# A decoder layer on eight cores: keys projected ahead of queries, splits and turns moved between steps, gates spread after four half products

## Chip, cores, metric

Trainium2, all 8 cores of one chip, two sequences (200 tokens) of the batch on each core, no exchange between cores. The metric is the device time of the slowest core, in microseconds; the number quoted is the median of the runs.

## What is computed

```python
x = x + self_attention(layernorm(x), qkv_w, out_w, decay_alpha)   # 16 heads of 32, logits / sqrt(32) - alpha * |i - j|
x = x + cross_attention(layernorm(x), ctx, W_qkv, W_proj)         # ctx: 722 rows a sequence, softmax over them
x = x + mixture(layernorm(x), router_w, expert_w)                 # 16 experts of 512 x 512, the 6 best of each token
```

x is (16, 100, 512), ctx is (16, 722, 512), everything is float32. A core has 100 tokens times two sequences.

## The kernel before, in words

**Precision by halves.** Every large product is made from float16 halves: a float32 operand is split into a high part (ScalarE, line 659 for weights) and a low part (VectorE, line 893; for ctx GpSimd, line 576), and `product` (line 1274) adds hi x hi, hi x lo and lo x hi: 12 matmuls for a depth of 512. The weights come in pieces in the order of `PIECES` into four buffers `raw`; `load` on SyncE (line 466) asks for piece n when piece n - 4 is fully split, so the place of a split in VectorE's order also sets when a transfer starts.

**Orders written by hand.** Each engine has one list of instructions, in order; semaphores tie them. The front: layer norm, queries and keys (line 1302 on, banks 4 to 7 by turns), values, scores of self-attention in four halves m = 0..3 (`scores`, L1320), on VectorE `logits(m)` (L973 and the maximum L976) and `invert_sums(m)` (L982), on ScalarE `exponentials(m)` (L739), on GpSimd `scale_probs(m)` (L564), on TensorE `turn_probs(m)` (L1332), on ScalarE `turned_probs(m)` (L746), then `attend` (L1343). Between them stand fill points F1 to F10: units of the projection of ctx to keys ("K", u, half) and values ("V", b, c), made into banks 0 and 1 by turns; `evacuate(point)` empties the units of a point on ScalarE (k_hi L770, VA L776) and then on VectorE (k_lo L1032, VA L1037). A unit may only start when the unit two before it has been emptied.

**Cross-attention in units and steps.** A unit u = 0..7 is four heads of a sequence, a step c = 0..5 is 128 of the 722 context rows; (u, c) names a step. TensorE in a step: scores (L1533), scores for the maxima of the next unit (L1475), the turn of the attended values of the unit before (`turn_attended`, L1509, at c = 5), weighted values of three steps ago (L1501), and a part of a fill unit. `turn_max` (L1484) at c = 3 brings the four maxima of the next unit to one row. VectorE: `maximum` (L1124), `normalise` at c = 3, `evacuate`, `attended_again_lo` (L1141) at c = 5, and the low parts of the experts' weights by `SPLIT_LO_AT`. ScalarE: two exponentials (L848, L850), `attended_again_hi` (L832), high parts by `SPLIT_AT`. GpSimd: P_lo = P - P_hi (L612) in each step and `add_parts` (L606). M0 to M4 are the steps of the first maxima. The router of the first sequence (R, G) and the plain expert products of its tokens (E, 0 to 3) are fills in units 6 and 7, E 4 to 7 are in the tail.

**Tail.** Third norm and router of the second sequence (VectorE, L1051 to L1225), half products of experts 0 to 7 for its 100 tokens (48 matmuls each) into `HALF_BANKS`; after product 2 the gates are spread to all partitions by `spread_gates` (L1562) into four banks (`GATE_GROUPS`), which ScalarE empties (L873), and the tokens are turned (I1). VectorE multiplies each product by its gate (L1016) and GpSimd adds (L626). Then experts 8 to 15 for all 200 tokens into bank pairs (`EBANKS`); the fifth of them and later ones wait for VectorE's multiplication four before.

## Time and profile before

| | us |
|---|---|
| median of 3 runs | 246.34 (246.29 to 261.71) |
| the profiled execution | 245.45 |
| its span, slowest core (core 3) | 243.7 |
| spans of the eight cores | 239.9 to 243.7 |
| TensorE busy | 220.8 (91%) |
| VectorE busy | 174.2 (71%) |
| ScalarE busy | 153.3 (63%) |
| GpSimd busy | 136.0 (56%) |

The span runs from the first to the last instruction of a core; the execution's own time has 1.75 us around it. PE is TensorE, DVE VectorE, ACT ScalarE, POOL GpSimd, SP SyncE. Matmuls are pipelined, so their shown durations overlap; what a row says in brackets is how long the engine stood before it and what released it.

### The profile page before, as it was taken

The numbers are of one execution on the slowest core, as the hardware profiler recorded it, in microseconds if no ns is written. First come the engines' busy times: TensorE is split into PE (matmuls) and PEld (weight loads), VectorE is DVE, ScalarE is ACT, GpSimd is POOL, SyncE is SP. The second block draws the span as 40 slices with busy tenths as digits, with TensorE's granted clock in tenths as the row PEclk, the third lists the DMA queues.
The fourth block names the chain that finished last, engine by engine and source line by source line (L and its number), as shares of the span: only waits on it lengthen the run. The fifth ranks groups of instructions, "written<-read, shape, count | busy, mean of one in ns | idle before, by whom it ended". The sixth has DMA issues, their size and how long they took to land.

```text
span 243.7 us, 6556 instructions; the slowest of 8 cores (239.9 to 243.7 us)
## 1 busy us (share of the span) xinstructions
PE 220.8 (91%) x2625; PEld 169.5 (70%) x2625; DVE 174.2 (71%) x315; ACT 153.3 (63%) x375; POOL 136.0 (56%) x135
## 2 busy tenths in 40 slices
PE   7399898999999979998999877978699799999994
PEld 3297446555586656765666556968689799999993
DVE  1758898487656754679796885799533989899543
ACT  2759799997464345887998979569333396333000
POOL 5089934705054014666788755558689835503992
PEclk9979999999999999999999999799999999999999
DMA  6999893418906980849479920001589144650001
GB/s 185 282 280 305 309 297 113 172 26 282 170 15 111 132 207 3 127 173 231 73 193 176 352 85 3 3 3 8 96 273 382 77 143 143 239 175 4 0 3 67
DMA packets 11802, 36.03 MB, mean 148 GB/s; under 512 B 4018, under 2 KB 7858, under 8 KB 8826
## 3 DMA queue, kind: packets, MB, share of 16 engines
q1 hardware_dynamic: 11772, 35.62, 52.6%
q8 instruction: 21, 0.34, 0.5%
q14 instruction: 9, 0.07, 0.1%
HBM read 30.14 MB, written 0.42 MB: 125 GB/s over the span
## 4 chain that ended last, share of the span: by engine, by line
PE 60%; DVE 13%; ACT 9%; DMA 9%; POOL 3%; issue 3%; SPq 1%; ACTq 0%; DVEq 0%
PE psum L1274 48%; DMA raw<-xqkv_w 5%; DMA raw<-qkv_w 4%; DVE negm L1124 4%; PE psum L1475 3%; POOL P_lo L612 3%; PE psum L1533 2%; ACT probs L739 2%; ACT wx_hi L659 2%; PE psum L1501 2%; DVE ew_lo L893 2%; ACT P_hi L848 1%; ACT P L850 1%; DVE wqkv_lo L893 1%; PE psum L1484 1%
## 5 line engine op out<-in xcount | busy, mean ns | idle before, releaser
L612 POOL TENSOR_TENSOR P_lo<-P,P_hi 128x400 f16<-128x400 f32 (+1 forms) x48 | 52.0, 1092 | 39.1 <-ACT P L850 38.9
L1274 PE MATMUL psum<-nT_hi,ew_hi 128*128 128x100 f16 (+1 forms) x384 | 67.5, 223 | 0.2 <-ACT plain L764 0.2
L1274 PE MATMUL psum<-nT_hi,ew_lo 128*128 128x100 f16 (+1 forms) x384 | 67.7, 223 | 0.0
L1274 PE MATMUL psum<-nT_lo,ew_hi 128*128 128x100 f16 (+1 forms) x384 | 67.6, 223 | 0.0
L893 DVE SCALAR_TENSOR_TENSOR ew_lo<-raw,ew_hi 128x512 f16<-128x512 f32 x64 | 49.0, 809 | 0.8 <-ACT ew_hi L659 0.7
L659 ACT ACTIVATE ew_hi<-raw 128x512 f16<-128x512 f32 x64 | 37.1, 633 | 11.2 <-DMA raw<-expert_w 10.4
L1274 PEld LDWEIGHTS psum<-nT_hi,ew_hi 128*128 128x128 f16 x384 | 37.9, 99 | 0.5 <-ACT plain L764 0.4
L1274 PEld LDWEIGHTS psum<-nT_lo,ew_hi 128*128 128x128 f16 x384 | 37.9, 99 | 0.1
L1274 PEld LDWEIGHTS psum<-nT_hi,ew_lo 128*128 128x128 f16 x384 | 37.9, 99 | 0.0
L626 POOL TENSOR_TENSOR acc<-acc,tmp 128x400 f32<-128x400 f32 (+1 forms) x15 | 24.3, 1623 | 20.5 <-DVE tmp L1016 18.8
L1124 DVE TENSOR_REDUCE negm<-psum 100x1 f16<-100x722 f32 x32 | 28.9, 907 | 8.9 <-PE psum L1475 8.6
L848 ACT ACTIVATE P_hi<-psum 128x400 f16<-128x400 f32 (+1 forms) x48 | 24.3, 506 | 12.2 <-PE psum L1533 11.6
L850 ACT ACTIVATE P<-psum 128x400 f32<-128x400 f32 (+1 forms) x48 | 24.3, 506 | 0.0
L576 POOL TENSOR_TENSOR ctx_lo<-raw,ctx_hi 128x722 f16<-128x722 f32 x8 | 12.3, 1562 | 18.2 <-ACT ctx_hi L659 18.2
L1274 PE MATMUL psum<-ctx_hi,wx_hi 128*128 128x361 f16 x64 | 20.3, 317 | 1.4 <-DVE k_lo L1032 0.8
L1274 PE MATMUL psum<-ctx_hi,wx_lo 128*128 128x361 f16 x64 | 20.3, 317 | 0.0
L1274 PE MATMUL psum<-ctx_lo,wx_hi 128*128 128x361 f16 x64 | 20.2, 316 | 0.0
L1475 PE MATMUL psum<-KS,QS 96*100 96x361 f16 x64 | 15.9, 330 | 2.9 <-DVE negm L1124 2.9
L1274 PE MATMUL psum<-wx_hi,ctx_hi 128*128 128x512 f16 (+1 forms) x48 | 18.2, 379 | 0.0
L1274 PE MATMUL psum<-wx_lo,ctx_hi 128*128 128x512 f16 (+1 forms) x48 | 18.2, 379 | 0.0
L1274 PE MATMUL psum<-wx_hi,ctx_lo 128*128 128x512 f16 (+1 forms) x48 | 18.2, 379 | 0.0
L1501 PE MATMUL psum<-VA,P_hi 128*128 128x65 f16 (+1 forms) x192 | 17.3, 192 | 0.8 <-POOL P_lo L612 0.7
(165 smaller groups left out, 506.6 us busy)
## 6 DMA issues: line engine op xcount, KB each, us to landing
raw<-expert_w SPq DMA_DIRECT2D x16, 1024.0 KB, 7.3
raw<-xqkv_w SPq DMA_DIRECT2D x3, 1024.0 KB, 9.1
raw<-ctx SPq DMA_DIRECT2D x4, 722.0 KB, 9.5
KS<-k_hi SPq DMA_DIRECT2D x16, 180.5 KB, 4.7
raw<-qkv_w SPq DMA_DIRECT2D x2, 1024.0 KB, 11.8
KS<-k_lo SPq DMA_DIRECT2D x8, 180.5 KB, 5.8
raw<-qkv_w SPq DMA_DIRECT2D x2, 512.0 KB, 6.7
raw<-out_w SPq DMA_DIRECT2D x1, 1024.0 KB, 6.2
```

The costliest lines, as they stand in the source:

```text
L576: pool.tensor_tensor(lo[:, kd, :], raw_of(piece)[:, kd, :], hi[:, kd, :], ALU.subtract).then_inc(split_lo_pool, 1)
L612: pool.tensor_tensor(P_lo[r][0:m, 0:HB * T], P32[n % len(P32)][0:m, :], P_hi[r][0:m, 0:HB * T], ALU.subtract).then_inc(p_los, 1)
L626: pool.tensor_tensor(a, a, t, ALU.add).then_inc(e_add, 1)
L659: last = act.activation(split_of(piece)[0][:, kd, :], raw_of(piece)[:, kd, :], ACT.Copy, scale=weight_scale(piece))
L739: last = act.activation(pr, pr, ACT.Exp, bias=sm_max[b][:, h:h + 1], accum_out=sm_sum[b][:, h:h + 1])
L848: act.activation(P_hi[r][0:m, 0:HB * T], bank(4 + n % 2, m, HB * T), ACT.Exp, scale=SCALE)
L850: act.activation(P32[n % len(P32)][0:m, :], bank(4 + n % 2, m, HB * T), ACT.Exp, scale=SCALE).then_inc(p_exp, 1)
L893: dve.scalar_tensor_tensor(out=lo[:, kd, :], in0=raw_of(piece)[:, kd, :], scalar=weight_scale(piece), in1=hi[:, kd, :], op0=ALU.mult, op1= ...
L1124: dve.tensor_reduce(negm[:, h:h + 1], psum[0:T, bk:bk + 2, 0:SH], AX.XY, ALU.max, negate=True).then_inc(max_rd, 1)
L1274: mm = pe.matmul(dst, a, b, start=(n == 0), stop=(n == 3 * KD - 1), skip_group_check=parts > 1)
L1475: mm = pe.matmul(bank(max_bank(h) + i, T, SH), QS[0:SROWS, j, f, tokens(b)], KS[u // 2 % 2][0:SROWS, j, u % 2, SH * i:SH * i + SH], start= ...
L1501: pe.matmul(psum[:, 6 + u % 2, o:o + VW], P_hi[r][0:m, q], VA[b][0:m, c, h, :], start=(c == 0 and j == 0), stop=False, skip_group_check=True)
```

## The change

1. Front. The pieces of qkv_w come in the order keys, queries, values. TensorE makes the four keys' products first; banks of the queries' products wait for both halves of the keys' evacuation (ScalarE and VectorE). ScalarE: four `keys_out`, `queries_out(0)`, split of the values' piece, three `queries_out`. VectorE: `keys_out` (each followed by a wait for ScalarE's half), then the split of the values' piece; the split of xqkv keys stands between `logits(0)` and `v_out(1)`, F1's evacuation between `logits(2)` and `logits(3)`. ScalarE evacuates F1 ahead of the split of xqkv values.
2. The values' unit ("V", 0, 5) gets a point of its own, F11; on ScalarE and VectorE the second half of the wp split goes ahead of its evacuation.
3. Low parts of experts 4 to 7 move to other steps, as the table `_lo` below gives them; at c = 4 they go ahead of the evacuation.
4. From unit 5 on the turn of attended values is issued after the fills of step 5, and its evacuation is at c = 0 of the next unit (for the last, after the loop).
5. Tail. `HALF_BANKS` is (2, 3, 4, 5, 7, 6, 2, 3), gates are spread after half product 3 instead of 2, into banks 7, 6, the free fill bank, and behind the half product in bank 5; VectorE waits for all gates before it multiplies product 3.

```diff
-PIECES = [("qkv", 0, KD), ("qkv", 1, KD), ("qkv", 2, KD), ...
+PIECES = [("qkv", 1, KD), ("qkv", 0, KD), ("qkv", 2, KD), ...
...
-        ("F9", [("K", 2, 1)]), ("F10", [("K", 3, 0), ("K", 3, 1), ("V", 0, 5)])):
+        ("F9", [("K", 2, 1)]), ("F10", [("K", 3, 0), ("K", 3, 1)]),
+        ("F11", [("V", 0, 5)])):
...
-    _lo = {4: ((4, 4), (4, 4), (4, 5), (5, 2)), 5: ((5, 4), (5, 5), (6, 1), (6, 2)), 6: ((6, 4), (6, 5), (6, 5), (7, 1)),
-           7: ((7, 2), (7, 4), (7, 4), (7, 5))}.get(_unit, ((_unit, 2), (_unit, 4), (_unit, 4), (_unit + 1, 1)))
+    _lo = {4: ((4, 4), (4, 5), (5, 4), (5, 4)), 5: ((5, 4), (6, 4), (6, 5), (6, 5)), 6: ((6, 5), (7, 0), (7, 1), (7, 2)),
+           7: ((7, 3), (7, 4), (7, 4), (7, 5))}.get(_unit, ((_unit, 2), (_unit, 4), (_unit, 4), (_unit + 1, 1)))
...
-HALF_BANKS = (2, 3, 4, 7, 6, 5, 2, 3)
+HALF_BANKS = (2, 3, 4, 5, 7, 6, 2, 3)
...
-GATE_GROUPS = ((7, 0, range(0, 5)), (6, 0, range(5, 10)), (5, 0, range(10, 15)), (FILL_NO["R", 1] % 2, 0, range(15, E)))
+GATE_GROUPS = ((7, 0, range(0, 5)), (6, 0, range(5, 10)), (FILL_NO["R", 1] % 2, 0, range(10, 15)),
+               (HALF_BANKS[3], KD * T, range(15, E)))
...
+        def turn_step(u):
+            return NC if u > KD else NC - 1
...
             act.wait_ge(qkb_ld, 16)
-            qk_out(0)
-            qk_out(1)
-            qk_out(2)
-            split_piece("qkv", 2)
-            qk_out(3)
             act.wait_ge(kbd_set, 1)
-            qk_out(4)
-            qk_out(5)
-            qk_out(6)
-            qk_out(7)
+            for f in range(KD):
+                keys_out(f)
+            queries_out(0)
+            split_piece("qkv", 2)
+            for f in range(1, KD):
+                queries_out(f)
...
             exponentials(1)
+            evacuate("F1")
             split_piece("xqkv", 2)
-            evacuate("F1")
...
             split_half("wp", 0, 1)
+            evacuate("F11")
...
-                if c == 5 and u > 0:
+                if c == turn_step(u) and u > 0:
                     attended_again_hi(u - 1)
+                if c == 0 and turn_step(u - 1) == NC:
+                    attended_again_hi(u - 2)
...
-            split_piece("qkv", 1)
-            split_piece("qkv", 2)
+            split_piece("qkv", 0)
...
-            keys_out(4)
-            keys_out(5)
-            keys_out(6)
-            keys_out(7)
+            for f in range(KD):
+                keys_out(f)
+                dve.wait_ge(k_ev, f + 1)
+            split_piece("qkv", 2)
             dve.wait_ge(rows_ld, 16)
             v_out(0)
             dve.wait_ge(decay_set, H)
             logits(0)
+            split_piece("xqkv", 1)
+            v_out(1)
             logits(1)
-            v_out(1)
-            split_piece("xqkv", 1)
             invert_sums(0)
             logits(2)
+            evacuate("F1")
             logits(3)
             invert_sums(1)
-            evacuate("F1")
             split_piece("xqkv", 2)
...
+                if c == HB:
+                    split_low_parts((u, c))
                 evacuate((u, c))
...
+                if e == 3:
+                    dve.wait_ge(gate_ev, len(GATE_GROUPS))
                 dve.wait_ge(half_mm, e + 1)
...
-                need(pe, qk_ev, min(i - 3, KD))
-                w, f = i // KD, slice(i % KD * P, i % KD * P + P)
+                need(pe, k_ev, i - 3)
+                need(pe, k_ev2, i - 3)
+                w, f = 1 - i // KD, slice(i % KD * P, i % KD * P + P)
...
-                if c == 5 and u > 0:
+                if c == turn_step(u) and u > 0:
                     turn_attended(u - 1)
                 if n >= PV_LAG:
                     weighted_values(n - PV_LAG)
                 fill((u, c))
+                if c == NC - 1 and turn_step(u) == NC:
+                    turn_attended(u - 1)
...
-                if e == 3:
+                if e == 4:
                     spread_gates()
                     fill("tail6")
```

## Rows read from the trace of the kernel before

**Rows 1.** The list of cores: span and mean granted clock.

```profile
core 3: 243.7 us, clock 0.986
```

**Rows 2.** The chain that ended last, in time: start, duration (us), what.

```profile
16.97 11.32 DMA raw<-xqkv_w
...
28.31 2.19 ACT wx_hi L659 x4
...
30.50 5.78 ACT probs L739 x32
...
174.44 2.13 PE psum L1274 x48
...
196.49 43.58 PE psum L1274 x624
```

**Rows 3.** TensorE's timeline: start, duration (us), operation, [idle before it, releaser].

```profile
25.36 0.89 PE L1320 MATMUL psum<-kbd,qT 128*100 128x400 f32 x2 [0.83 <-DVE kbd L953]
...
86.72 0.34 PE L1484 MATMUL psum<-ident,negm 100*1 100x100 f16 x4 [1.48 <-DVE negm L1124]
...
111.45 0.51 PE L1475 MATMUL psum<-KS,QS 96*100 96x361 f16 x2 [0.81 <-DVE negm L1124]
...
150.44 0.18 PE L1274 MATMUL psum<-rT_hi,nT_hi 128*100 128x16 f16 x1 [0.58 <-DVE nT_lo L1042]
...
151.98 0.83 PE L1475 MATMUL psum<-KS,QS 96*100 96x361 f16 x2 [0.65 <-DVE negm L1124]
...
160.48 0.34 PE L1484 MATMUL psum<-ident,negm 100*1 100x100 f16 x4 [1.60 <-DVE negm L1124]
...
194.54 0.22 PE L1562 MATMUL psum<-ident,gate_hi 100*128 100x100 f16 x1 [1.25 <-DVE gate_lo L1225]
```

**Rows 4.** Core 3 by windows: PE, PEld, DVE, ACT, POOL busy, granted clock, DMA.

```profile
152.00:154.00 2.00, 2.00 (x23) 1.75 (x24) 1.16 (x3) 0.98 (x3) 1.60 (x2) 0.51 0.00 0
...
154.00:156.00 2.00, 2.00 (x31) 1.91 (x30) 1.18 (x7) 0.49 (x2) 0.00 (x0) 0.64 0.00 0
```

**Rows 5.** Timelines of VectorE, ScalarE and GpSimd, 29 to 45 us.

```profile
29.97 0.99 DVE L976 TENSOR_REDUCE sm_max<-probs 100x8 f32<-100x800 f32 x1
...
31.50 2.48 DVE L893 SCALAR_TENSOR_TENSOR wx_lo<-raw,wx_hi 128x512 f16<-128x512 f32 x4
...
37.81 0.19 DVE L982 RECIPROCAL sm_sum<-sm_sum 100x8 f32<-100x8 f32 x1
...
39.79 3.40 DVE L893 SCALAR_TENSOR_TENSOR wx_lo<-raw,wx_hi 128x512 f16<-128x512 f32 x4
...
43.12 0.90 ACT L746 ACTIVATE pT<-psum 100x400 f32<-100x400 f32 x2
...
38.08 1.52 POOL L564 TENSOR_TENSOR probs<-probs,sm_sum 100x800 f32<-100x800 f32 x1 [2.38 <-DVE sm_sum L982]
```

**Rows 6.** VectorE's timeline around the first maxima and in unit 1.

```profile
80.97 0.69 DVE L1037 SCALAR_TENSOR_TENSOR VA<-psum,VA 82x512 f16<-82x512 f32 x1 [2.19 <-ACT VA L776]
...
81.58 1.28 DVE L893 SCALAR_TENSOR_TENSOR wop_lo<-raw,wop_hi 128x512 f16<-128x512 f32 x2
...
107.88 0.54 DVE L1032 SCALAR_TENSOR_TENSOR k_lo<-psum,k_hi 128x361 f16<-128x361 f32 x1 [1.64 <-ACT k_hi L770]
...
108.33 2.07 DVE L893 SCALAR_TENSOR_TENSOR ew_lo<-raw,ew_hi 128x512 f16<-128x512 f32 x2
```

**Rows 7.** Timelines of GpSimd and VectorE, unit 7 and the tail.

```profile
165.40 5.93 POOL L612 TENSOR_TENSOR P_lo<-P,P_hi 128x400 f16<-128x400 f32 x4 [0.75 <-ACT P L850]
...
172.16 1.84 POOL L612 TENSOR_TENSOR P_lo<-P,P_hi 128x400 f16<-128x400 f32 x2
...
165.03 1.88 DVE L893 SCALAR_TENSOR_TENSOR ew_lo<-raw,ew_hi 128x512 f16<-128x512 f32 x3
...
169.28 2.60 DVE L893 SCALAR_TENSOR_TENSOR ew_lo<-raw,ew_hi 128x512 f16<-128x512 f32 x2
...
222.06 0.98 DVE L1016 TENSOR_TENSOR tmp<-psum,gateB 128x800 f32<-128x800 f32 x1
```

More of the change, by code:

```diff
@@ L53 @@
 IDLE_PRODUCTS = 5
-PIECES = [("qkv", 0, KD), ("qkv", 1, KD), ("qkv", 2, KD), ("ctx0", 0, KD // 2), ("ctx0", 1, KD // 2), ("xqkv", 1, KD),
+PIECES = [("qkv", 1, KD), ("qkv", 0, KD), ("qkv", 2, KD), ("ctx0", 0, KD // 2), ("ctx0", 1, KD // 2), ("xqkv", 1, KD),
           ("xqkv", 2, KD), ("wo", 0, KD), ("xqkv", 0, KD), ("ctx1", 0, KD // 2), ("expert", 0, KD), ("ctx1", 1, KD // 2),
@@ L470, in _ @@
             first, halves = raw_of(0), (slice(0, KD // 2), slice(KD // 2, KD))
-            sp.dma_start(first[:, halves[0], :], qkv_w[0][:, halves[0], :]).then_inc(first_ld, 16)
+            sp.dma_start(first[:, halves[0], :], qkv_w[1][:, halves[0], :]).then_inc(first_ld, 16)
             sp.dma_start(ident[:], ident_in).then_inc(ident_ld, 16)
-            sp.dma_start(first[:, halves[1], :], qkv_w[0][:, halves[1], :]).then_inc(raw_ld[0], 16)
+            sp.dma_start(first[:, halves[1], :], qkv_w[1][:, halves[1], :]).then_inc(raw_ld[0], 16)
             sp.dma_start(decay_row[:], decay).then_inc(decay_ld, 16)
@@ L693, in _ @@
             for kd in range(KD // 2):
-                split(chunks_of(PIECE["qkv", 0])[kd])
+                split(chunks_of(PIECE["qkv", 1])[kd])
             for b in range(LB):
@@ L697, in _ @@
             for kd in range(KD // 2, KD):
-                split(chunks_of(PIECE["qkv", 0])[kd])
+                split(chunks_of(PIECE["qkv", 1])[kd])
             act.wait_ge(sp_dve, 1)
@@ L861, in _ @@
                     gate_exp(0)
+            attended_again_hi(NU - 2)
             attended_again_hi(NU - 1)
@@ L927, in _ @@
             for kd in range(KD // 2):
-                split(chunks_of(PIECE["qkv", 0])[kd])
+                split(chunks_of(PIECE["qkv", 1])[kd])
             for b in range(LB):
@@ L935, in _ @@
             for kd in range(KD // 2, KD):
-                split(chunks_of(PIECE["qkv", 0])[kd])
+                split(chunks_of(PIECE["qkv", 1])[kd])
             dve.wait_ge(sp_act, 1)
@@ L942, in _, with keys_out @@
                                      op0=ALU.max, op1=ALU.add).then_inc(sp_dve, 1)
-            split_piece("qkv", 1)
-            split_piece("qkv", 2)
+            split_piece("qkv", 0)
             dve.wait_ge(qkb_ld, 16)
             dve.wait_ge(kbd_set, 1)
-            def keys_out(i):
-                dve.wait_ge(qk_mm, i + 1)
+            def keys_out(f):
+                dve.wait_ge(qk_mm, f + 1)
                 for j in range(HB // 2, HB):
                     r = slice(HD * j, HD * j + HD)
-                    last = dve.tensor_scalar(kbd[r, i - KD, :, j, :],
-                                             psum[r, 4 + i % 4, 0:NTK].rearrange("p (b t) -> p b t", b=LB), 1.0 / WS,
-                                             qkb_col[r, i:i + 1], ALU.mult, ALU.add)
+                    last = dve.tensor_scalar(kbd[r, f, :, j, :], psum[r, 4 + f, 0:NTK].rearrange("p (b t) -> p b t", b=LB),
+                                             1.0 / WS, qkb_col[r, KD + f:KD + f + 1], ALU.mult, ALU.add)
                 last.then_inc(k_ev2, 1)
@@ L1119, in _ @@
             split_half("wp", 0, 1)
+            evacuate("F11")
             def maximum(h):
@@ L1162, in largest_logits, with split_low_parts @@
                 chain(dve.tensor_tensor(mask[:, b, :], rep[:, b, 0:E], lg_b, ALU.not_equal))
+            def split_low_parts(step):
+                for chunk in SPLIT_LO_AT.get(step, []):
+                    split(chunk)
             def router_softmax(b):
@@ L1198, in _ @@
                     normalise(u - 1)
+                if c == HB:
+                    split_low_parts((u, c))
                 evacuate((u, c))
-                if c == 5 and u > 0:
+                if c == turn_step(u) and u > 0:
                     attended_again_lo(u - 1)
-                for chunk in SPLIT_LO_AT.get((u, c), []):
-                    split(chunk)
+                if c == 0 and turn_step(u - 1) == NC:
+                    attended_again_lo(u - 2)
+                if c != HB:
+                    split_low_parts((u, c))
                 if (u, c) == STD_AT:
@@ L1213, in _ @@
                     residual_with_router(0)
+            attended_again_lo(NU - 2)
             normalise(NU - 1)
@@ L1462, in _ @@
             fill("F10")
+            fill("F11")
             def scores_for_max(h):
@@ L1538, in _ @@
                     scores_for_max((u + 1) * HB + c)
-                if c == 5 and u > 0:
+                if c == turn_step(u) and u > 0:
                     turn_attended(u - 1)
@@ L1572, in _ @@
                 for k, (gate_bank, _, _) in enumerate(GATE_GROUPS):
-                    if e >= 3 and gate_bank == bk:
+                    if e >= 4 and gate_bank == bk:
                         pe.wait_ge(gate_ev, k + 1)
```

19 lines of the change are left out of this document (9 added, 10 removed).

## Prediction

> **What bounds the kernel now.** I read the views in this order. The list of cores first: the metric is the slowest core, core 3, with a span of 243.7 us [rows 1]. Then the chain that ended last, in order of time: from 16.97 to 28.31 us it is the transfer of the keys' part of xqkv_w, then ScalarE without a gap (splitting that piece, 16 exponentials with their accumulator reads, the next piece), then TensorE nearly to the end: the last link is 43.58 us of 624 products [rows 2]. Then TensorE's timeline for its stalls, because where TensorE closes the chain only its stalls (and its clock) can be won back. The reader is to see the seven that the change can touch: 0.83, 1.48, 0.81, 0.58, 0.65, 1.60 and 1.25 us, together 7.2 us, every one ended by VectorE [rows 3]. Last the windows by clock: from 152 us on the granted clock is 0.51 and then 0.64, that is the 1.2 GHz level for (0.49 x 2 + 0.36 x 2) / 0.5 = 3.4 us, which costs 1.7 us [rows 4].
>
> **Front: keys ahead of queries, and a new order on VectorE.** Three effects.
> (1) Scores. They now wait only for the queries' evacuation by ScalarE; VectorE's eight small key evacuations run earlier, beside the queries' products. TensorE's 0.83 us at 25.36 goes [rows 3], so VectorE has the first logits about 0.9 us sooner. But this is off the path: everything behind waits for the transfer that lands at 28.3 [rows 2]. It is released by the split of the second qkv piece, which sits where it did, so I cost this gain at 0 (ends: -0.9 if something unseen passes it on, 0).
> (2) Second logits. VectorE now splits xqkv keys before v_out(1) and logits(1). The first high part is there at 28.31 + 2.19/4 = 28.9; four low parts take 2.5 to 2.6 (2.48 before) [rows 5], v_out 0.6, logits with its maximum 2.0 (twice 0.99): ready at 34.1 to 34.2. Before, this maximum was ready at 30.96 (29.97 + 0.99) [rows 5]. ScalarE ends its first eight exponentials at 30.50 + 5.78/2 = 33.4 [rows 2], so its second eight start 0.8 late, say 0.9 with the hand-over. ScalarE has no gap from there to the turned probabilities that attend(0) needs (43.12 + 0.90 = 44.02 [rows 5], attend(0) starts at 44.07): moving F1's evacuation ahead of the xqkv-values split changes their order, not their sum. So attend(0) is at least 0.9 late.
> (3) Third reciprocal. logits(3) now stands behind F1's evacuation, which waits for ScalarE's exponentials (33.4 + 0.9 + 2.9 = 37.2), two k_hi (0.4 each on ScalarE) and two k_lo. These end at 38.6; logits(3) takes 2.0, invert_sums(1) 0.2: 40.8, where it was 37.81 + 0.19 = 38.0 before [rows 5]. GpSimd then scales for 1.52 [rows 5], and the values' split starts on VectorE in the same moment. In the trace such a meeting cost: four splits took 3.40 beside GpSimd, 2.48 without [rows 5]. I give GpSimd 0.5 for it. Turned probabilities can start on TensorE at 42.8; they take 0.7, F3 1.85: 45.4 against 44.07, so +1.4. TensorE has no stall from 44.07 to 86.72 (no row of its timeline there names one), so the delay stays. The F1 fill itself moves up from 34.13 to about 32.3, but the turn it feeds does not. Ends of (2) and (3): 0 and +1.9 (GpSimd held by two splits); I take +1.4, the sum of the rows.
> A rule of the Trainium skill bears on this (SBUF — State Buffer, "SBUF: two separate sides"): VectorE with two SBUF inputs and GpSimd take a port pair in turns, each for a whole instruction. By that rule the scaling waits out one split at most, 0.6 to 0.7 us, and (3) would be +1.5; the rows agree with waits of about that size.
>
> **The clock behind it.** In this order TensorE ends F2 at about 40.0 (K00's low part at 38.1, product 1.9) and has nothing until 42.8: 2.8 us, after another 1.1 us of waiting shortly before. The longest waits after which the clock stayed up are 1.48 and 1.60 us, with dense products around them; it fell at 152 after 0.58 and 0.65 us around the router's narrow products [rows 3, 4]. Bounds: 0, and +1.7 (half of 3.4 us). 2.8 us is beyond every wait that left the clock up, so I take +1.7. This is the weakest term.
>
> **F11: values' evacuation behind the second half of wp.** VectorE waits 2.19 us before VA and then has two splits to do, 1.28 us, before the first maximum [rows 6]. In the wait they are free (ScalarE waits 2.1 us for the same product). Everything to the turn at 86.72 is VectorE's: three maxima, a k_lo, a maximum. The turn comes 1.2 earlier, and TensorE's products end at 85.24, so of its 1.48 stall 0.25 remains. Ends 0 and -1.48; I take -1.2.
>
> **Low parts ahead of the evacuation at c = 4.** In unit 1 k_lo is followed by two splits in 2.07 us [rows 6], then by the maximum that TensorE misses by 0.81 at 111.45 [rows 3]. Their high parts are ready before that step, and VectorE idles 1.64 us before k_lo [rows 6], so both splits fit ahead. Ends 0 and -0.81; I take -0.8. In units 2 to 4 nothing is evacuated at c = 4 and no stall is touched; the wait for unit 5's first maximum hangs on the split at (4,5), which keeps a chunk: 0.
>
> **Units 5 and 6: low parts and turns moved.** Splits leave (5,2), (5,5), (6,1), (6,2), and the low part of the turn leaves (5,5). After nT_lo VectorE had attT_lo and a split (0.8 together) before the maximum that ends TensorE's 0.65 stall; then the split at (6,2), some 0.6 (three took 1.88 [rows 7]), stands before the router's softmax, and that before the maximum that ends the 1.60 stall [rows 3]. Walked through with the same durations, the turn of unit 7's maxima comes at 159.3 instead of 160.48 if the clock still falls at 152, at 158.1 if it doesn't: -1.2 or -2.4. The waits that led into the fall shrink from 1.23 to 0.6 us, so I lean to the second and take -2.0 (ends -1.0, -2.6). The turns now stand behind products on TensorE; they wait for nothing that was not late anyway: 0.
>
> **Unit 7.** What left arrives here: from (6,5) on VectorE has ten splits instead of seven. GpSimd closes this stretch: four P_lo in 5.93, 1.48 each, where two alone took 1.84, 0.92 each [rows 7]. TensorE's last products wait for it. The first four are already slowed; two more become so, 2 x 0.5, less what idles: +0.5 (ends 0, and 3 x 0.65 = +1.9).
>
> **Tail: gates behind four halves.** TensorE does half 3 (2.13 us [rows 2]) instead of waiting 1.25 for gate_lo [rows 3], so it is 1.25 ahead. VectorE isn't: its splits of expert 8 fill its time until the I1 turn, and it goes on without a gap to the multiplication at 222.06, done 223.04 [rows 7]. TensorE's fifth full expert needs it and started at 196.49 + 5 x 2.13 + 4 x 4.12 = 223.6 (4.12 = (43.58 - 5 x 2.13)/8 [rows 2]). It can gain only 0.5 of the 1.25. Ends 0, -1.25; I take -0.5. The new bank map makes no bank late; the wait for all gates before product 3 on VectorE is over long before.
>
> **Sum.** +1.4 + 1.7 - 1.2 - 0.8 - 2.0 + 0.5 - 0.5 = -0.9 us. The profiled execution took 245.45 us (243.7 plus 1.75 around it), so it would take 244.5; the median of the runs shown, 246.34, lies 0.9 above it, so I predict 245.4. TensorE would get back 5 us of stalls in the units and lose 3 of them in the front.
>
> **Rivals.**
> A: the clock stays up in the front (chance 0.25). For it: the wait has dense products on either side, and 1.60 us did nothing. Then -2.6: 243.7.
> B, slower (0.20): VectorE, not GpSimd, chokes at (6,5) to (7,2). Five splits now stand between the residual (done 164.9) and the gateT copy, whose bank TensorE's expert 3 needs at 168.1. At 0.65 each the copy ends at 168.7, which GpSimd's own lateness (1.2 us) hides. But two splits beside GpSimd took 2.60, 1.3 each [rows 7]: then it ends at 171.9, 3.8 late, 2.6 behind the slack, 2.1 more than I charged: +1.2, 247.5. From about 1.1 us a split the sum is above zero. Against it: three splits at 165.03 beside GpSimd's P_lo took 1.88, 0.63 each [rows 7].
> C (0.12): the front costs nothing, because ScalarE's chain has slack that the profile hides, and the clock holds everywhere: -1.2 - 0.8 - 2.4 - 0.5 = -4.9, 241.4.
> My forecast has 0.43; in it is also that some moved parts simply don't matter.
>
> **Range and chances.** 8 in 10: 242.6 to 248.0; it leaves out most of C and the far end of B. A measurement of this kernel tells about 2% (4.9 us) from no change. Faster by more: half of C and a little of A, 0.08. Slower by more: the end of B, 0.04. Within: 0.88.
>
> **What would show it.** Right: scores start near 24.4; attend(0) (L1343) at 45.4 or later, with a TensorE wait of 2 to 3 us before the second turn (L1332) near 42.8, and a granted clock near 0.5 after it; the L1484 turn after the wp splits 1.2 closer to attend(0); no 0.81 us wait in unit 2; no 0.5 clock near 150; L1562 without a wait; a new wait of 0.7 before the fifth full expert. The prediction is wrong if attend(0) is not later than before, if the distance from the first to the last L1484 does not shrink, or if the last products wait for VectorE.

## The result and the profile after

The changed kernel took 248.36 us (median of 6 runs, 247.80 to 266.63); the kernel before took 246.26 beside it (median of 6). The ratio is 1.0078, with a 95% interval of 1.0043 to 1.0113: 1.1 to 2.8 us slower. The forecast was 245.4, with 248.0 as its upper end; the measured time lies above that end, and the change went the other way than forecast. (In some executions the cores of one die run at a lower clock and the time is 15 us or more longer; the ratios here leave these out, the medians contain them.)

The list of cores of the changed kernel; core 3 is again the slowest [rows 1]:

```profile
core 3: 246.9 us, clock 0.970
```

I follow both kernels by the starts of five instructions on all eight cores: attend(0), the turns of the first, seventh and eighth unit's maxima (L1484 before), and the first product that spreads the gates (L1562 before). Ahead of them stands the landing of xqkv_w's keys, taken as the start of ScalarE's split of it. Means over the cores, in us; in brackets the number of cores that show the 1.2 GHz level there:

| | before | after |
|---|---|---|
| landing | 27.8 | 29.6 |
| landing to attend(0) | 15.8 (0) | 18.8 (3) |
| to the first turn | 42.6 | 41.5 |
| to the seventh turn | 59.5 | 58.9 |
| to the eighth turn | 13.4 (7) | 10.9 (0) |
| to the gates' spreading | 33.9 (2) | 37.3 (5) |
| to the end | 49.2 | 48.3 |
| span, mean of the cores | 242.2 | 245.4 |

The rows of this table add up: +1.8 +3.1 -1.1 -0.6 -2.5 +3.4 -0.9 = +3.2. Without the landing it is +1.4, which lies inside the 1.1 to 2.8 of the timed runs. The front and the stretch from unit 7 to the gates lose, the three stretches between them gain. TensorE's timeline of core 3 after the change (start, duration, operation, [idle before it, releaser]), against [rows 3]:

```profile
41.89 0.33 PE L1292 MATMUL psum<-ctx_hi,wx_hi 128*128 128x361 f16 x1 [1.33 <-DVE k_lo L1038]
...
46.28 0.89 PE L1351 MATMUL psum<-ident,probs 100*100 100x100 f32 x8 [2.38 <-POOL probs L570]
...
92.01 0.34 PE L1504 MATMUL psum<-ident,negm 100*1 100x100 f16 x4 [0.28 <-DVE negm L1131]
...
153.63 0.31 PE L1529 MATMUL psum<-ident,att 100*128 100x100 f32 x1 [1.10 <-POOL att L612]
161.83 0.34 PE L1504 MATMUL psum<-ident,negm 100*1 100x100 f16 x4 [0.21 <-DVE negm L1131]
...
171.02 0.27 PE L1292 MATMUL psum<-nT_hi,ew_hi 128*128 128x100 f16 x1 [1.60 <-DVE gateT L1060]
...
177.26 0.20 PE L1521 MATMUL psum<-VA,P_hi 82*128 82x65 f16 x1 [0.90 <-POOL P_lo L618]
...
226.52 0.26 PE L1292 MATMUL psum<-nT_hi,ew_hi 128*128 128x200 f16 x1 [1.16 <-DVE tmp L1022]
```

The reader is to see that what was to go did go: 1.48 is now 0.28, 1.60 is 0.21, and no wait stands at the scores, at unit 2's maximum, at the clock's old place or at the gates. But five others stand, 2.38, 1.10, 1.60, 0.90 and 1.16, 7.1 us together, four of them where nothing stood (the 0.90 was 0.51), and GpSimd or VectorE ends every one. Two were forecast, 2.38 (as 2 to 3 us) and 1.16 (as 0.7). Two waits of the front have grown as well: 1.33 ahead of F2 was 0.82, and 1.02 ahead of F1 was 0.59. The scores start at 26.9 on this core, not near 24.4: in this execution the whole front stands later. The windows of core 3 (columns as in [rows 4]) show the clock, which no longer falls at 152:

```profile
47.80:51.20 3.40, 3.40 (x36) 2.05 (x38) 1.78 (x4) 3.40 (x18) 2.06 (x3) 0.50 0.00 0
152.00:158.00 6.00, 4.86 (x86) 4.06 (x85) 4.15 (x9) 5.69 (x14) 5.08 (x5) 1.00 0.01 3
170.60:174.10 3.50, 3.08 (x42) 3.08 (x43) 3.47 (x9) 1.32 (x4) 2.76 (x3) 0.51 0.18 5
```

0.50 and 0.51 are the 1.2 GHz level: once in the front, once behind the wait of 1.60.

**The front.** Timelines of VectorE and GpSimd on core 3, against [rows 5]:

```profile
31.29 4.06 DVE L901 SCALAR_TENSOR_TENSOR wx_lo<-raw,wx_hi 128x512 f16<-128x512 f32 x4 [0.81 <-ACT wx_hi L665]
...
36.88 0.99 DVE L982 TENSOR_REDUCE sm_max<-probs 100x8 f32<-100x800 f32 x1
```

```profile
27.04 6.56 POOL L582 TENSOR_TENSOR ctx_lo<-raw,ctx_hi 128x722 f16<-128x722 f32 x4 [2.63 <-ACT ctx_hi L665]
...
44.38 1.86 POOL L570 TENSOR_TENSOR probs<-probs,sm_sum 100x800 f32<-100x800 f32 x1 [4.80 <-DVE sm_sum L988]
```

The four low parts took 4.06, where [rows 5] have 2.48 for the same four. Before the change they started at 31.50, behind GpSimd's low parts of ctx; now they stand in the middle of them. So the second maximum is ready 7.2 us behind the landing (before: 2.6) and ScalarE waits for it:

```profile
37.90 0.38 ACT L743 ACTIVATE probs<-probs,sm_max 100x100 f32<-100x100 f32 x1 [2.19 <-DVE sm_max L982]
```

**Unit 7.** The same engines of core 3, against [rows 7]:

```profile
166.21 1.88 DVE L901 SCALAR_TENSOR_TENSOR ew_lo<-raw,ew_hi 128x512 f16<-128x512 f32 x3
...
168.19 2.61 DVE L901 SCALAR_TENSOR_TENSOR ew_lo<-raw,ew_hi 128x512 f16<-128x512 f32 x2
170.72 0.24 DVE L1060 COPY gateT<-psum 16x100 f32<-16x100 f32 x1
```

```profile
166.61 6.34 POOL L618 TENSOR_TENSOR P_lo<-P,P_hi 128x400 f16<-128x400 f32 x4 [0.60 <-ACT P L855]
```

Three splits take 0.63 each, as before the change; two more at 1.3 each stand right ahead of the copy of gateT, for whose bank TensorE's E3 waits. That is rival B's mechanism, with its slow price for two of the five splits.

### The profile page after: what moved, and what is told of

Its sections match the earlier page's. It is cut to its first block, busy times and chain, and to the rows that moved or that the text cites. A ratio compares the mean times of both kernels' runs of the same rounds, so it can differ in the third digit from the quotient of the medians.

```text
span 246.9 us, 6563 instructions; the slowest of 8 cores (243.9 to 246.9 us)
## 1 busy us (share of the span) xinstructions
PE 223.8 (91%) x2625; PEld 171.1 (69%) x2625; DVE 176.3 (71%) x315; ACT 153.3 (62%) x375; POOL 138.5 (56%) x135
## 4 chain that ended last, share of the span: by engine, by line
PE 47%; DVE 17%; DMA 12%; POOL 10%; issue 7%; ACT 4%; SPq 1%; POOLq 1%; ACTq 0%; DVEq 0%
PE psum L1292 36%; DVE ew_lo L901 7%; POOL acc L632 6%; DMA raw<-qkv_w 5%; DMA raw<-xqkv_w 5%; PE psum L1495 3%; DVE negm L1131 2%; PE psum L1553 2%; DMA raw<-expert_w 2%; DVE wx_lo L901 2%; PE psum L1521 1%; POOL att L612 1%; POOL probs L570 1%; DVE tmp L1022 1%; ACT P_hi L853 1%
## 5 line engine op out<-in xcount | busy, mean ns | idle before, releaser
L618 POOL TENSOR_TENSOR P_lo<-P,P_hi 128x400 f16<-128x400 f32 (+1 forms) x48 | 52.0, 1092 | 35.4 <-ACT P L855 35.2
L901 DVE SCALAR_TENSOR_TENSOR ew_lo<-raw,ew_hi 128x512 f16<-128x512 f32 x64 | 48.1, 799 | 2.1 <-ACT ew_hi L665 2.0
L632 POOL TENSOR_TENSOR acc<-acc,tmp 128x400 f32<-128x400 f32 (+1 forms) x15 | 24.4, 1624 | 20.5 <-DVE tmp L1022 18.8
L582 POOL TENSOR_TENSOR ctx_lo<-raw,ctx_hi 128x722 f16<-128x722 f32 x8 | 12.7, 1617 | 22.0 <-ACT ctx_hi L665 22.0
L1292 PE MATMUL psum<-ctx_hi,wx_lo 128*128 128x361 f16 x64 | 20.9, 326 | 0.0
L1292 PE MATMUL psum<-ctx_lo,wx_hi 128*128 128x361 f16 x64 | 20.7, 323 | 0.0
L1521 PE MATMUL psum<-VA,P_hi 128*128 128x65 f16 (+1 forms) x192 | 17.5, 192 | 1.0 <-POOL P_lo L618 1.0
L1292 PE MATMUL psum<-wx_hi,ctx_hi 128*128 128x512 f16 (+1 forms) x48 | 18.2, 379 | 0.0
L1292 PE MATMUL psum<-wx_hi,ctx_lo 128*128 128x512 f16 (+1 forms) x48 | 18.2, 379 | 0.0
L1292 PE MATMUL psum<-wx_lo,ctx_hi 128*128 128x512 f16 (+1 forms) x48 | 18.2, 379 | 0.0
L1553 PEld LDWEIGHTS psum<-QS,KS 97*128 97x128 f16 (+1 forms) x192 | 13.1, 102 | 6.0
## 6 DMA issues: line engine op xcount, KB each, us to landing
raw<-ctx SPq DMA_DIRECT2D x4, 722.0 KB, 11.1
```

Source lines behind the costliest of these rows:

```text
L582: pool.tensor_tensor(lo[:, kd, :], raw_of(piece)[:, kd, :], hi[:, kd, :], ALU.subtract).then_inc(split_lo_pool, 1)
L618: pool.tensor_tensor(P_lo[r][0:m, 0:HB * T], P32[n % len(P32)][0:m, :], P_hi[r][0:m, 0:HB * T], ALU.subtract).then_inc(p_los, 1)
L632: pool.tensor_tensor(a, a, t, ALU.add).then_inc(e_add, 1)
L901: dve.scalar_tensor_tensor(out=lo[:, kd, :], in0=raw_of(piece)[:, kd, :], scalar=weight_scale(piece), in1=hi[:, kd, :], op0=ALU.mult, op1= ...
L1292: mm = pe.matmul(dst, a, b, start=(n == 0), stop=(n == 3 * KD - 1), skip_group_check=parts > 1)
L1521: pe.matmul(psum[:, 6 + u % 2, o:o + VW], P_hi[r][0:m, q], VA[b][0:m, c, h, :], start=(c == 0 and j == 0), stop=False, skip_group_check=True)
```

## The experiments

The first four separate the parts. Their ratios have wide intervals, so the parts are told apart by the stretches of one profile each, and the times only say whether they contradict. All the stretches below are read as in the table above; "held" and "fell" are cores without and with the 1.2 GHz level between 30 and 50 us.

**e_front**: before with part 1 alone. **e_keys**: of part 1 only the order of keys and queries; these hunks of the change's diff are left out:

```diff
             exponentials(1)
-            evacuate("F1")
             split_piece("xqkv", 2)
+            evacuate("F1")
...
             logits(0)
-            split_piece("xqkv", 1)
-            v_out(1)
             logits(1)
+            v_out(1)
+            split_piece("xqkv", 1)
             invert_sums(0)
             logits(2)
-            evacuate("F1")
             logits(3)
             invert_sums(1)
+            evacuate("F1")
```

> The kernel before with part 1 alone (keys first, and the front's new order on ScalarE and VectorE). In the two profiled executions so far the split of xqkv_w's keys starts at 27.8 us in the mean of the eight cores before and at 29.7 after, and from there to attend(0) it is 15.8 us before and 18.3 after (19.7 on the three cores whose clock falls there). Theory 1, the order itself brings the transfer later: 29.7 here too, attend(0) 4.4 to 6 later than before, and with the half-clock stretch at 152 us of before still there the kernel takes 250.5 to 251. Theory 2, the landing is a matter of the execution: 27.8 here, attend(0) 2.5 to 4 later, 249 to 250. Rival as predicted, +1.4 and +1.7 for the clock: 247.8 to 249.4. From attend(0) to the first turn of maxima 42.6 by all of them, as F11 isn't in it.

> The kernel before with keys projected first and nothing else: the first two logits, v_out(1), the split of xqkv keys and F1's evacuation stand in the order of before on VectorE, and F1 behind the split of xqkv values on ScalarE. Theory 1 (the order of keys and queries brings the transfer later): landing 29.7 in the mean, attend(0) 1.9 later, 248.2. Theory 2 (the loss is VectorE's new order alone, the landing is chance): landing 27.8, distance to attend(0) 15.8, no wait over 1 us of TensorE before the second turn of probabilities, no half clock near 46 us, 246.3 within 0.5. Rival: keys first gains, scores about 0.9 sooner and the transfer with them: 245.4.

e_front: ratio 1.0162 (0.9948 to 1.0375, so the times alone don't tell it from no change), landing at 28.0, landing to attend(0) 18.6 to 20.4 held, 20.0 to 21.1 on the five cores that fell, 42.7 to the first turn. e_keys: ratio 0.9983 (0.9931 to 1.0035), landing 28.8, 15.6 to 15.9 on seven cores, 17.2 on one that fell. So the order of keys and queries alone gives 0.15 us where the clock holds (15.61 for 15.76), and the loss is VectorE's and ScalarE's new order. One core fell, though, and took 17.2; the same is seen on one core of e_best and of e_best2 below, which have this front too: 3 cores of 24. With the front of before it is 3 of 48, one in e_warm7 and two in e_notail. "The landing is a matter of the execution" is borne out: over all 16 profiles its mean of eight cores lies between 27.8 and 30.3, 29.1 with keys first (10 profiles) and 28.7 with queries first (6). Of the +1.8 in the table up to about 0.4 may belong to the change; these runs can't tell.

**e_rest**: part 1 undone, the rest as changed. **e_oldlow**: as changed, with the table of low parts of before.

```diff
-    _lo = {4: ((4, 4), (4, 5), (5, 4), (5, 4)), 5: ((5, 4), (6, 4), (6, 5), (6, 5)), 6: ((6, 5), (7, 0), (7, 1), (7, 2)),
-           7: ((7, 3), (7, 4), (7, 4), (7, 5))}
+    _lo = {4: ((4, 4), (4, 4), (4, 5), (5, 2)), 5: ((5, 4), (5, 5), (6, 1), (6, 2)), 6: ((6, 4), (6, 5), (6, 5), (7, 1)),
+           7: ((7, 2), (7, 4), (7, 4), (7, 5))}
```

> The changed kernel with part 1 undone (parts 2 to 5 on the front of before). If the front is what lost: 246.3 - 1.2 (F11) - 0.6 (low parts ahead of the evacuation in unit 1) - 2.0 to -2.6 (units 5 and 6) + 1.7 to 2.3 (unit 7) - 0.6 (tail) = 243 to 244, and the turn of unit 7's maxima comes 4 us earlier than before. Rival, the later parts lose too because unit 7 costs more (gateT wait 1.6, P_lo waits 0.9, the clock falling in some cores): 245.5 to 246.5, no difference. In it E3's fill should wait 1.6 for gateT as in the changed kernel.

> The changed kernel with the table of low parts of before (all else as changed). Theory: the ten splits from (6,5) on are what makes E3's fill wait 1.60 for gateT and starves GpSimd's P_lo; with seven of them the gateT wait is under 0.3, from the turn of unit 7's maxima to the spreading of the gates it is 2 us shorter than the 36.6 of the changed kernel, and from the turn of unit 6's maxima to that of unit 7's it is longer than 10.9 (11.8 to 12.5, since splits stand at (6,1) and (6,2) again): in sum 1 us faster than the changed kernel, 247.3. Rival: the two cancel, 248.3; second rival: the clock falls again at 152, 249.

e_rest: ratio 0.9894 (0.9729 to 1.0060); 41.4, 58.9 and 10.9 as in the changed kernel, then 37.4 to the spreading (35.6 to 36.0 on three cores that held the clock, 36.8 to 40.8 on those that fell) and the wait of 1.60 for gateT. The two longest, 39.6 and 40.8, are in part something else: TensorE stands there twice with no releaser in the profile, 2.8 us on core 2 and 2.9 on core 6 (the first of the two on core 6):

```profile
181.38 0.20 PE L1296 MATMUL psum<-nT_hi,ew_hi 128*128 128x100 f16 x1 [1.67 <-issue]
```

The gains of the units are there without part 1, and part 1 is what turns them into a loss. The times of this run alone don't show it (its interval contains 1); e_t1, e_warm7 and e_notail below share these parts and lie at 0.989 to 0.990 with intervals below 1, about 1% faster than before. e_oldlow: ratio 1.0103 (1.0013 to 1.0193). No wait for gateT, and 35.2 instead of 37.3 to the spreading; but 12.9 instead of 10.9 ahead of it. Its rival, "the two cancel", was right: the table moves two microseconds from one stretch into the next. On cores that hold the clock the trade is 1.8 against 1.2 (12.7 and 34.5, for 10.9 and the 35.6 of e_rest), so the new table would win 0.6 there; more falls of the clock in unit 7 (5 cores for 4, and most of them twice as long) take that back. The times don't tell the two kernels apart.

**e_split**, **e_f1**: keys first, and one half of the new order each: the split of xqkv keys ahead of v_out(1) and logits(1), or F1's evacuation ahead of the split of xqkv values (ScalarE) and of logits(3) (VectorE).

> Keys first, and of VectorE's new order only this: the split of xqkv keys stands ahead of v_out(1) and logits(1); F1's evacuation is where it was. From the landing of xqkv keys to attend(0) it was 15.6 us with keys first alone, and 18.0 to 18.7 (20.0 with the clock fallen) with the whole new order. Theory: these four low parts meet GpSimd's low parts of ctx, which were hidden behind logits(0), logits(1) and v_out(1) before, and the two hold each other up: four splits in 4.1 to 4.6 us instead of 2.5, the second maximum 2.2 to 2.7 late for ScalarE, distance 18.0 or more on nearly every core, TensorE waiting over 1 us for V or for the second scaled probabilities. Rival, as predicted: 2.5 us for the splits, 0.9 late, distance 16.5.

> Keys first, and of the new order only this: F1's evacuation ahead of the split of xqkv values on ScalarE and ahead of logits(3) on VectorE. As predicted, the third reciprocal comes later by k_lo and its wait for ScalarE, and the split of values starts with the scaling: distance from landing to attend(0) 16.0 to 17.0 instead of 15.6. Theory that the splits beside ctx are the whole loss: 15.6 within 0.2. Rival, F1's order is the main loss: 17.5 or more, with TensorE waiting 2 us or more for the second scaled probabilities.

e_split: 254.03 us in its one run, on a core whose transfer landed at 32.6; four low parts in 3.7 to 5.0 us on seven cores, second maximum 6.7 to 8.2 behind the landing, distance 17.4 and 18.1 held, 19.1 to 21.0 on six that fell. TensorE's wait sits at F2 (core 3):

```profile
41.54 0.33 PE L1270 MATMUL psum<-ctx_hi,wx_hi 128*128 128x361 f16 x1 [3.41 <-DVE k_lo L1028]
```

e_f1: 17.5 to 19.7 on six cores, all of which fell (two cores of this profile ran at the low clock from 24 us on and are left out). Less the 1.5 us that a fall costs in the front (e_warm, below) that is an estimate of 16.0 to 18.2, 16.7 to 17.0 on four of the six: about +1.1 against before, near the prediction's figure, and the theory that F1's place costs nothing falls. On core 4 the wait is at the second turn:

```profile
42.29 0.89 PE L1329 MATMUL psum<-ident,probs 100*100 100x100 f32 x8 [2.56 <-POOL probs L564]
```

Its three times, all near 267, can't be compared. So each half alone opens a gap of 2.6 to 3.4 us on TensorE. Together they don't cost the sum: attend(0) comes 10.7 us behind the end of the second maximum on the two cores that held the clock in e_split, and 11.1 with the whole order, so F1's place adds 0.4 to a maximum that is late already.

**e_noctx**: as changed, but GpSimd writes zeros in place of two of ctx's low parts (that part of the computation is left out).

```diff
                 hi, lo = split_of(piece)
+                if piece == PIECE["ctx0", 1]:
+                    pool.memset(lo[:, kd, :], 0.0).then_inc(split_lo_pool, 1)
+                    return
                 pool.tensor_tensor(lo[:, kd, :], raw_of(piece)[:, kd, :], hi[:, kd, :],
```

> The changed kernel, but GpSimd writes zeros (a memset) in place of the low parts of the second half of the first sequence's ctx; those two low parts are left out of the computation. So VectorE's four low parts of xqkv keys, ahead of v_out(1), no longer stand beside subtractions on GpSimd. Theory: the missing 1.4 us of the front is this meeting. Then the four splits take 2.5 to 3.0 instead of 3.7 to 5.7, the second maximum is ready 5.6 to 6.0 behind the landing instead of 6.7 to 8.9, and attend(0) comes 16.7 to 17.3 behind the landing where the clock holds (17.8 to 18.7 in the changed kernel), 18.2 to 18.8 where it falls: the +1.4 that was predicted. Rival: the splits still take 4 us and the distance stays at 18.5; then something else slows them (the transfer of the next piece, the shared buffer).

Timelines of GpSimd and VectorE of this kernel, core 1:

```profile
24.85 3.08 POOL L585 TENSOR_TENSOR ctx_lo<-raw,ctx_hi 128x722 f16<-128x722 f32 x2 [0.46 <-ACT ctx_hi L668]
27.86 1.35 POOL L583 MEMSET ctx_lo<- 128x722 f16 x2
```

```profile
28.86 2.50 DVE L904 SCALAR_TENSOR_TENSOR wx_lo<-raw,wx_hi 128x512 f16<-128x512 f32 x4 [0.17 <-ACT wx_hi L668]
```

2.50 on six cores, 2.49 on two, with a memset still running beside the first split; the second maximum 5.7 behind the landing (6.4 and 6.6 on two cores whose scores were late); distance 16.8 to 17.7 held. On five cores it is 16.78 to 16.80: +1.0 against before. The prediction's order of work, with its four splits at 2.5, is here, at +1.0 where it said +1.4. Here, in the changed kernel and in e_warm attend(0) comes 11.1 us behind the end of the second maximum on every one of the 19 cores that held the clock; what differs is when that maximum ends. On four of the changed kernel's five such cores it ends 6.8 to 7.5 behind the landing, and these other 1.2 to 1.8 us are the meeting of two engines' subtractions. The fifth, core 1, is another case. Its splits took 2.48, but the scores were late, so VectorE began them 1.7 us behind the landing:

```profile
28.94 0.99 DVE L979 SCALAR_TENSOR_TENSOR probs<-psum,decay_bias 100x800 f32<-100x800 f32 x1 [0.65 <-PE psum L1339]
...
30.87 2.48 DVE L901 SCALAR_TENSOR_TENSOR wx_lo<-raw,wx_hi 128x512 f16<-128x512 f32 x4
```

Its 17.8 matches the 17.5 and 17.7 of the two late cores of e_noctx. The time of e_noctx's one run was 247.21.

**e_warm**: as changed, with 12 products into a free bank while TensorE waits ahead of the second turn. **e_warm7**: e_rest with the same kind of product in unit 7.

```diff
             fill("F2")
+            filled(pe, ("K", 0, 1))
+            keep_warm(fill_bank(("K", 1, 1)), wx[1][0], 12)
             turn_probs(1)
...
+                if (u, c) == (NU - 1, HB - 1):
+                    keep_warm(3, wop_hi, 8)
                 fill((u, c))
...
             for n in range(NSTEP - PV_LAG, NSTEP):
+                if n > NSTEP - PV_LAG:
+                    keep_warm(3, wop_hi, 3)
                 weighted_values(n)
```

> The changed kernel with 12 products of 400 columns into a free bank, whose result nothing reads, while TensorE waits ahead of the second turn of probabilities. They prove what the clock alone costs there. Theory: with the wait filled the granted clock stays at 2.4 GHz between 40 and 52 us on all eight cores, and the distance from landing to attend(0) is 17.8 to 18.7 on all of them, where it is 19.4 to 20.2 on cores that fell: 1.4 us. Rival: the fall has another cause (it comes in the same place in some cores), or the idle products take TensorE longer than the wait and the distance stays at 20.

> Parts 2 to 5 on the front of before, plus idle products of 400 columns into a free bank, whose result nothing reads: 8 ahead of E3's fill at (7,3), where TensorE waits 1.6 us for gateT, and 3 ahead of each of the last two weighted values. Theory: the clock falls at 163 to 173 because of the waits in unit 7, so no core falls there, and from the turn of unit 7's maxima to the spreading of the gates it is 35.6 to 36.0 on all cores (mean 37.3 without the idle products); ratio to before 0.980 to 0.986. Rival: it falls all the same, as it did when the gateT wait was 0.25, because the narrow products of this unit and not the waits lead to it; mean 37 and ratio 0.99. A third: idle products lengthen the stretch by their own time, 0.5 to 1.

e_warm: no core falls behind that wait, and the distance is 17.4 to 18.6 on seven cores (mean 18.2, for 19.7 on the three that fell in the changed kernel), 19.1 on one that fell earlier, at 37.4, and was back at 41. The idle products fill the wait (core 7):

```profile
43.46 2.19 PE L1312 MATMUL psum<-wx_hi 128*128 128x400 f16 x12
46.01 0.89 PE L1351 MATMUL psum<-ident,probs 100*100 100x100 f32 x8 [0.36 <-POOL probs L570]
```

```profile
40.00:52.00 12.00, 10.31 (x92) 6.00 (x90) 8.96 (x14) 11.84 (x49) 6.55 (x5) 1.00 0.20 62
```

Time of its one run 249.03, with a landing of 30.3: the landing hides what the clock gave back. e_warm7: no core falls in unit 7 (5 of 8 in e_rest), eighth turn to spreading 35.6 to 36.6, mean 35.8 instead of 37.4; ratio 0.9888 (0.9823 to 0.9953), which the times don't tell from e_rest's. Of the 1.5 us between the two means only about 0.9 is the clock: the waits without a releaser come to 0.8 us in the mean of e_rest and 0.1 here. In both places filling the wait kept the clock up. A fall costs about 1.5 us in the front; in unit 7, less the waits without a releaser, it costs 1.2 to 1.5 on the four cores of e_rest that were low for 3.4 us, and 2.2 on core 6, which was low for 6.8 us.

**e_t1**: e_rest with two low parts of expert 6 behind the copy of gateT.

```diff
-    6: ((6, 5), (7, 0), (7, 1), (7, 2))
+    6: ((6, 5), (7, 0), (7, 3), (7, 3))
```

> Parts 2 to 5 on the front of before, as the run without part 1, with one difference: two low parts of expert 6 move from (7,1) and (7,2) to (7,3), behind the copy of gateT. Theory (two splits beside GpSimd's P_lo hold the copy up, and the wait of 1.60 is what lets the clock fall at 163 to 172): E3's fill waits under 0.3 for gateT, no core falls there, and from the turn of unit 7's maxima to the spreading of the gates it is 34.3 to 35.0 on all cores instead of 35.6 to 40.8; ratio to before 0.980 to 0.987. Rival 1: the two splits beside P_lo only move, GpSimd's P_lo is then the bound and the stretch stays at 35.6. Rival 2: the clock falls anyway, in as many cores: then the copy wasn't its cause, 0.989.

Ratio 0.9899 (0.9835 to 0.9962). The wait for gateT is 0.25, yet the stretch is 36.5 (six cores fell) and 36.0 and 36.5 on the two that held. My theory falls. The first rival holds, GpSimd is the bound: TensorE now waits for it, on core 2

```profile
169.00 0.30 PE L1532 MATMUL psum<-ident,att 100*128 100x100 f32 x1 [0.67 <-POOL att L612]
169.90 0.20 PE L1524 MATMUL psum<-VA,P_hi 128*128 128x65 f16 x1 [0.38 <-POOL P_lo L618]
171.24 0.20 PE L1524 MATMUL psum<-VA,P_hi 82*128 82x65 f16 x1 [0.96 <-POOL P_lo L618]
```

The second rival holds too: as many cores fall as before, six for five, without the wait for gateT. So that wait is not the only thing there that can let the clock fall; e_warm7 filled it and the waits behind it.

**e_tail**: before with part 5 alone. **e_notail**: e_rest without part 5.

> The kernel before with part 5 alone. As predicted the tail gains 0.5: from the last turn of attended values to the spreading 18.85 at most on cores where that was 17.5 (half product 3 is 2.13, the wait for gate_lo goes), from there to the end 49.1 - 1.9 = 47.2. Theory now: VectorE's order sets the end, so from the spreading to the end it is 48.1 to 48.4, TensorE waits 0.8 to 1.2 before the fifth full expert, and the sum of both stretches is 0.3 to 0.6 longer than the 66.6 of before on cores without a fallen clock.

> The run on the front of before (parts 2 to 5) with part 5 undone as well: parts 2 to 4 alone. The profiles say that from the last turn of attended values to the spreading it is 17.5 us before (16.7 where the gates are no longer late) and 18.85 with part 5, and from the spreading to the end 49.1 and 48.1. Theory: the tail's change is worth nothing or loses 0.3 to 0.5, since VectorE and not TensorE sets the end; this kernel is then 0 to 0.5 faster than parts 2 to 5 together, ratio to before 0.987 to 0.990. As predicted (tail gains 0.5): 0.992.

e_tail: on core 2, which held the clock in both kernels, 34.8 from the eighth turn to the spreading (33.4 before) and 48.0 to the end (49.1): 82.8 against 82.5. The wait for the gates goes, and TensorE stands instead before the fifth full expert (core 0; 1.15 on core 1):

```profile
220.82 0.26 PE L1277 MATMUL psum<-nT_hi,ew_hi 128*128 128x200 f16 x1 [0.78 <-DVE tmp L1017]
```

Its one run took 246.02. e_notail: ratio 0.9900 (0.9857 to 0.9943), as with part 5 (0.9894). No gain of the tail's change is seen either way; a loss of 0.3 is below what these times can show.

**e_best**, **e_best2**: keys first in the order of e_keys, parts 2 to 5, the idle products of unit 7; in e_best2 also

```diff
-    4: ((4, 4), (4, 5), (5, 4), (5, 4)), 5: ((5, 4), (6, 4), (6, 5), (6, 5))
+    4: ((4, 4), (4, 4), (5, 4), (5, 4)), 5: ((5, 5), (6, 4), (6, 5), (6, 5))
```

> Keys first, with VectorE's order and F1's places as before, parts 2 to 5, and the idle products of unit 7. Theory, the sum of what was measured stage by stage: 15.6 from landing to attend(0), 41.4, 58.9, 10.9, 35.6, 48.1: with a landing of 28.3 to 30.5 the slowest core's span is 239.5 to 241.5, the kernel 242.5 to 243.5, ratio to before 0.985 to 0.989. Rival: keys first leaves slack in ScalarE's chain so short that the clock falls in the front on some core, as on one core of the run with keys first alone: ratio 0.990 to 0.995.

> The same, with the low parts of expert 4 at (4,4), (4,4), (5,4), (5,4) and the first of expert 5 at (5,5): two splits instead of three beside GpSimd's addition of the attended values, and none at (4,5) ahead of a maximum. Theory: TensorE's wait of 1.10 before the turn of the attended values at (5,5) goes down to 0.5 or less (the addition takes 1.4 instead of 2.04), its wait of 0.86 at (5,0) to 0.3, together 0.8 to 1.1 from the first to the seventh turn of maxima (58.9 before); ratio 0.003 to 0.004 lower than without. Rival: the split at (5,5) delays the first maximum of unit 6 and the stretch from the seventh turn of maxima to the eighth grows by as much, no difference.

e_best: ratio 0.9933 (0.9896 to 0.9969), above what the sum of stretches gave; the stretches came as expected (15.6, 41.4, 58.9, 10.9, 35.6) on five cores, but one fell in the front (17.2), as the rival had it, and on the slowest TensorE stood for 2.25 us at 190.66 with nothing in the profile that releases it. e_best2: ratio 0.9905 (0.9874 to 0.9935), 1.7% under the changed kernel's. From the first to the seventh turn it is 57.8 instead of 58.9, to the eighth 11.1 instead of 10.9; TensorE's timeline (core 1) has 0.51 for the 1.10 and none for the 0.86:

```profile
145.98 0.30 PE L1529 MATMUL psum<-ident,att 100*128 100x100 f32 x1 [0.51 <-POOL att L612]
```

GpSimd's addition ahead of it takes 1.44 beside two splits, 2.04 beside three, 0.45 beside none. Whether e_best2 is faster than e_best the times don't tell (intervals overlap); the stretches say 0.9. Both are faster than the kernel before, by 0.7% and 1%, and their ratios lie below the changed kernel's.

## Why the prediction was wrong, by its own steps

Without the landing, which wasn't forecast to move, the stretches give +1.4 where the sum said -0.9. Of the 2.3 between them 1.5 is unit 7's, 1.0 the tail's, 0.2 the low parts' at c = 4 and 0.1 F11's; units 5 and 6 give 0.5 more than forecast. The front's two terms add up to what was measured, each with an error.

- **"Unit 7: +0.5" is the step that failed most.** From the eighth turn to the spreading the mean grew by 3.4. Of that 1.4 is the tail's part (34.8 in e_tail for 33.4). On cores that hold the clock unit 7 adds 0.9 (35.65 in e_rest and e_warm7). The rest is 1.1: some 0.9 for the clock (1.2 in the changed kernel, less the 0.3 that it had cost there before) and 0.2 for waits of TensorE without a releaser. The step had +0.5 and no clock. It named GpSimd as what closes the stretch, and TensorE waits first for VectorE's copy of gateT. That is rival B's mechanism, in part: of the five splits ahead of the copy three took 0.63 and two 1.3, and E3 is 1.60 late. B priced all five alike, and I had set it aside because three splits nearby took 0.63 each; both prices of [rows 7] came true side by side. That TensorE still lost only 0.9 is luck. A wait of 1.30 for GpSimd's addition, in the timeline before and not in the sum, went with the turn that was moved:

```profile
172.25 0.30 PE L1509 MATMUL psum<-ident,att 100*128 100x100 f32 x1 [1.30 <-POOL att L606]
```

  What B left out is what the waits do to the clock.
- **"Front: ... so +1.4".** The scores came without a wait and the 2.38 stands where it was told. The steps behind the second maximum are right: they make attend(0) 11.2 us later than it, and it is 11.1. The term was mis-sized: 2.0 to 2.8 us on the cores that held the clock. In step (2), "four low parts take 2.5 to 2.6" took the duration of before, when GpSimd had ended its low parts of ctx; moved up, they met it and took 3.7 to 4.3 on seven cores. With the meeting taken away (e_noctx) it is 2.5 and +1.0. I had weighed such a meeting in (3), for the scaling (1.86 against 1.52: 0.3 for my 0.5), and not asked in (2) who else works at that moment. The Trainium skill (SBUF — State Buffer, "SBUF: two separate sides") says that VectorE with two SBUF inputs and a GpSimd instruction that reads SBUF exclude each other for a whole instruction. This case's traces agree: beside the subtractions single splits of 0.68 take up to 2.53 in the changed kernel, beside the memset, which reads nothing, all four take 2.50 together.
- **"The clock behind it: +1.7".** Place right, 1.5 in size where it fell (e_warm), but on 3 of 8 cores, the slowest among them (5 of 8 in e_front). In the mean the wait that was too small and the clock that fell too seldom give +3.1, just as forecast: two errors that cancel, which is luck. On core 3 it is +3.7.
- **"F11: -1.2".** Right: 1.2 on six cores; 0.28 is left of the 1.48.
- **"Low parts ahead of the evacuation: -0.8".** 0.6: the wait of 0.81 is gone, 0.18 for GpSimd's addition is new.
- **"Units 5 and 6: -2.0".** 2.5 in the mean, 1.9 on core 2, which had held the clock before (12.88 to 10.93); it no longer falls at 152 on any core. That fall had cost 1.35 on three cores (14.23) and -0.2 to 0.3 on four, 0.5 in the mean, where the prediction put 1.7 on core 3. But "they wait for nothing: 0" for the turns was wrong: 1.10 at (5,5), where three splits stand beside GpSimd's addition. It is inside the 2.5.
- **"Tail: -0.5".** +0.3 on a core that held the clock (e_tail), +0.5 in the changed kernel's mean (1.4 ahead of the spreading, 0.9 back behind it): VectorE releases the fifth expert's bank 0.8 to 1.2 late on all but one core, for my 0.7, and the wait that went was 1.25 only on core 3, 0.2 to 0.7 on five others and under 0.15 on two.

Open: whether the order of the pieces moves the landing by up to 0.4 us; what holds TensorE for the single waits of 1 to 3.4 us without a releaser in the tail, on one or two cores of several profiles; which of unit 7's waits lets the clock fall (it fell without the one for gateT in e_t1); and why the same wait lets it fall on some cores and not on others.

## What to carry to other kernels

A duration taken from a trace belongs to its neighbours: before moving an instruction of VectorE or GpSimd that reads two operands from SBUF, list what the other one does at the new time, and price it there. Where two tables trade the same work, ask which stretch ends last after the move; here two microseconds came back in the next unit. A wait that can't be removed may be filled with products that nothing reads, if the clock falls behind it.

## What the runs showed of the hardware

The meeting isn't even. In the changed kernel four splits took 3.7 to 4.3 beside GpSimd (6.1 to 6.6 instead of 6.1 for its four) on seven cores; on core 1 they took the usual 2.48 and GpSimd 8.63, one of its four 4.08 instead of 1.56. Who goes first differs too. Ahead of (5,5) GpSimd's addition of 0.45 took 2.04 beside three splits in a row (1.88 together), so it came in only behind the last. In unit 7 the two splits of 1.3 went by turns with P_lo, which took 1.39 each instead of 0.94.

Waits of 2.38 in the front and of 1.60 in unit 7 stand on all eight cores of the changed kernel. TensorE fell to the 1.2 GHz level on three of them in the front and on five in unit 7.

And the landing of one transfer moved between profiles by more than most parts of this change: the mean of eight cores was 28.0 to 30.3 us with keys first and 27.8 to 29.3 with queries first.
